# Two-layer graph network: layer two gathers 391 dense chunks of edges, and reads its 410 columns through ScalarE copies

## The diff under test

Layer two's chunks are no longer padded: the sorted edges are cut into 391 chunks of 128 regardless of buckets (the last has 80), in 79 groups of five, and only these are gathered. The 410 columns remain: each is a pair of a chunk and a bucket that has edges in it, so a chunk over a border between buckets has two columns, and one column has keys only for its own bucket's edges.

- `rank_parts` replaces layer two's end of `rank_count`. It finds each column's bucket and chunk and packs its PSUM offset, its slot in the ring and the group that must have landed into one number; these are unpacked on one partition.
- `decode` yields the row for each column and place; TensorE adds the columns of one chunk together (four transposes, a copy by ScalarE, four products of 391 columns, placed among the last five groups of layer one), and VectorE copies the sum into `row_of`.
- SyncE counts landed groups in order, in `landed`, after the z table is stored.
- ScalarE loads each group's slots into registers, waits until the group that the last of its five columns needs has landed, and copies each column's chunk from its slot in the ring to one of 30 stages. TensorE reads the stage.
- GpSimd waits for `staged` where it waited for `nhot_used` in layer two.

The diff, without the declarations and the lines that only take parts of the old code away:

```diff
@@ -46,6 +46,13 @@
 GROUPS_BEFORE = [sum(GROUPS[:s]) for s in range(NSORT)]
 COLS_BEFORE = [sum(COLS[:s]) for s in range(NSORT)]
 WIDEST = max(CHUNKS)
+DENSE = -(-N_EDGES // P)
+DENSE_GROUPS = -(-DENSE // GROUP[LAST])
+DENSE_END = N_EDGES - (DENSE - 1) * P
+LATER_PARTS = BUCKETS[LAST] - 1
+assert CHUNKS[LAST] == DENSE + LATER_PARTS
+NQ = -(-CHUNKS[LAST] // P)
...
 LEAST_LAG = 4
 BATCH = 8
 BATCH_BUFS = 2
...
+        chunk_of_part = scratch[:, free:free + NQ * DENSE].rearrange("p (q c) -> p q c", c=DENSE)
+        free += NQ * DENSE
+        part_row_turned = scratch[:, free:free + NQ * P].rearrange("p (q n) -> p q n", n=P)
+        stage = scratch[:, 0:STAGES * D].rearrange("p (k d) -> p k d", d=D)
         first_hot = chunk_flat[:, 0:3 * BATCH_BUFS * FIRST * BATCH].rearrange(
             "p (k u w b) -> p k u w b", k=3, u=BATCH_BUFS, w=FIRST)
...
@@ -293,27 +322,38 @@
 
             return range(g * GROUP[s], min((g + 1) * GROUP[s], CHUNKS[s]))
 
+        def fetched(s, g):
+
+            return range(g * GROUP[s], min((g + 1) * GROUP[s], DENSE)) if s == LAST else members(s, g)
+
+        def fetch_groups(s):
...
             l, gg = int(s == LAST), (GROUPS_BEFORE[s] if s < LAST else 0) + g
-            same = [(t, h) for t in range(NSORT) if (t == LAST) == (s == LAST) for h in range(GROUPS[t])][:gg + 1]
-            return sum(16 * len(members(t, h)) for n, (t, h) in enumerate(same) if n % RING_L[l] == gg % RING_L[l])
+            same = [(t, h) for t in range(NSORT) if (t == LAST) == (s == LAST) for h in range(fetch_groups(t))][:gg + 1]
+            return sum(16 * len(fetched(t, h)) for n, (t, h) in enumerate(same) if n % RING_L[l] == gg % RING_L[l])
 
         def used_up_to(s, g, lag):
 
             l, gg = int(s == LAST), (GROUPS_BEFORE[s] if s < LAST else 0) + g - lag
             if gg < 0:
                 return CHUNKS_BEFORE[LAST] if s == LAST else 0
-            t = s if l else max(t for t in range(LAST) if GROUPS_BEFORE[t] <= gg)
-            return CHUNKS_BEFORE[t] + members(t, gg if l else gg - GROUPS_BEFORE[t])[-1] + 1
+            if l:
+                first_free = (g - RING_L[1] + 1) * GROUP[s] + LATER_PARTS
+                return min(CHUNKS[s], max(first_free, (gg + 1) * GROUP[s]))
+            t = max(t for t in range(LAST) if GROUPS_BEFORE[t] <= gg)
+            return CHUNKS_BEFORE[t] + members(t, gg - GROUPS_BEFORE[t])[-1] + 1
...
@@ -393,6 +433,13 @@
                     for q in range(Z_BUFS):
                         sp.wait_ge(z_stored[q], 32 * (-(-(2 * stored - q) // Z_BUFS)))
                     sp.sem_inc(z_parts, 1)
+            for g in range(DENSE_GROUPS):
+                if ends_layer(LAST, g):
+                    for i, _ in enumerate(fetched(LAST, g)):
+                        sp.wait_ge(got_last[1][i], 16)
+                else:
+                    sp.wait_ge(got[1][ring_group(LAST, g)], gathered_by(LAST, g))
+                sp.sem_inc(landed, 1)
             for g in range(0, NBANK, 2):
                 sp.wait_ge(out_ready, g + 1)
                 a0, a1 = groups[g]
...
@@ -423,14 +470,17 @@
                         pool.wait_ge(z_odd, min(TILES, EARLY_TILES + g * (TILES - EARLY_TILES) // EARLY_GROUPS))
                     elif s == LAST and g == RING_L[1]:
                         pool.wait_ge(z_parts, 2)
-                    if used:
+                    if used and s == LAST and g >= RING_L[1]:
+                        pool.wait_ge(staged, used)
+                    elif used:
                         pool.wait_ge(nhot_used, used)
-                    for i, k in enumerate(members(s, g)):
+                    for i, k in enumerate(fetched(s, g)):
+                        n = DENSE_END if s == LAST and k == DENSE - 1 else P
                         place = gathered_of[s][:, ring_group(s, g) * GROUP[s] + i]
-                        landed = got_last[s == LAST][i] if ends_layer(s, g) else got[int(s == LAST)][ring_group(s, g)]
+                        arrived = got_last[s == LAST][i] if ends_layer(s, g) else got[int(s == LAST)][ring_group(s, g)]
                         pool.indirect_dma_start(
-                            place if s == LAST else place.rearrange("p j d -> p (j d)"), None, z_table if s == LAST else h_table,
-                            bass.IndirectOffsetOnAxis(ap=row_of[s][:, k:k + 1], axis=0)).then_inc(landed, 16)
+                            place[0:n, :] if s == LAST else place.rearrange("p j d -> p (j d)"), None, z_table if s == LAST else h_table,
+                            bass.IndirectOffsetOnAxis(ap=row_of[s][0:n, k:k + 1], axis=0)).then_inc(arrived, 16)
 
         @block.scalar
...
+
+            act.wait_ge(parts_turned, 1)
+            nc.scalar.copy(part_row_turned.rearrange("p q n -> p (q n)"), ps[:, 7, 0:NQ * P]).then_inc(turned_read, 1)
 
...
+            for g in range(GROUPS[LAST]):
+                _, slots = nc.values_load_multi_w_load_instructions(
+                    slot_off[0:1, g:g + 1, 0:GROUP[LAST]].rearrange("p g i -> p (g i)"),
+                    engines=[mybir.EngineType.Activation], min_val=0, max_val=(RING_SLOTS - 1) * D,
+                    skip_runtime_bounds_check_because="a slot is a chunk modulo the ring")
+                act.wait_ge(landed, act.value_load(landed_need[0:1, g:g + 1], min_val=1, max_val=DENSE_GROUPS))
+                for i, k in enumerate(members(LAST, g)):
+                    if k >= STAGES:
+                        act.wait_ge(nhot_used, CHUNKS_BEFORE[LAST] + k + 1 - STAGES)
+                    nc.scalar.copy(stage[:, k % STAGES, :], gathered_rows[:, bass.ds(slots[i], D)]).then_inc(staged, 1)
+
             act.wait_ge(self_added, 13)
             act.wait_ge(nhot_used, sum(CHUNKS))
...
@@ -605,6 +669,52 @@
                 member_f = member_flat[:, 0:BUCKETS[s] * cols]
                 running_f = spare[0:EP, 0:BUCKETS[s] * cols]
                 return l, cs, row, low_i[:, cs], t0[:, cs], t1[:, cs], member_f, running_f
+
+            def rank_parts(adjust, count, lower, row_end):
+
+                s, nb = LAST, BUCKETS[LAST]
+                need_i, begin, upto, le_scr = need_i_all[:, 0:nb], need_f_all[:, 0:nb], upto_all[:, 0:nb], le_scr_all[:, 0:nb]
+                own(V.tensor_copy(begin, tot_ps[:, 0:nb]))
+                own(V.tensor_tensor_scan(upto, begin, begin, 0.0, ALU.add, ALU.bypass))
+                V.tensor_scalar(part_late[:, :], iota_f[0:1, 1:1 + RING_L[1]], float(GROUP[s] * P),
+                                upto_all[0:1, EARLY_PAIRS - 1:EARLY_PAIRS], ALU.mult, ALU.is_gt)
+                V.tensor_tensor(begin, upto, begin, ALU.subtract)
+                own(V.tensor_copy(need_i, upto))
+                own(V.tensor_scalar(need_i, need_i, 7, None, ALU.logical_shift_right))
+                V.tensor_scalar(part_of[:, :], part_late[:, :], 1.0, None, ALU.add).then_inc(part_ready, 1)
+                own(V.scalar_tensor_tensor(upto, need_i, 1.0, iota_f[:, 0:nb], ALU.add, ALU.add))
+                for q in range(NQ):
+                    last = V.tensor_scalar(le_scr, upto, pidx[:, q:q + 1], 0.0, ALU.is_le, ALU.add,
+                                           accum_out=bucket_of[:, q:q + 1])
+                    own(last)
+                V.tensor_tensor(part_chunk[:, :], pidx[:, 0:NQ], bucket_of[:, 0:NQ], ALU.subtract)
+                own(V.tensor_scalar(is_late[:, 0:NQ], bucket_of[:, 0:NQ], float(EARLY_PAIRS), None, ALU.is_ge))
+                V.tensor_scalar(part_slot_i[:, :], part_chunk[:, :], float(SLOT_MUL), None, ALU.mult)
+                V.tensor_scalar(part_group_i[:, :], part_chunk[:, :], float(GROUP_MUL), None, ALU.mult)
+                own(V.scalar_tensor_tensor(bucket_of[:, 0:NQ], is_late[:, 0:NQ], -float(EARLY_PAIRS), bucket_of[:, 0:NQ],
+                                           ALU.mult, ALU.add))
+                V.tensor_scalar(part_slot_i[:, :], part_slot_i[:, :], MOD_SHIFT, None, ALU.logical_shift_right)
+                own(V.tensor_scalar(part_group_i[:, :], part_group_i[:, :], MOD_SHIFT, None, ALU.logical_shift_right))
+                own(V.scalar_tensor_tensor(part_packed[:, :], part_slot_i[:, :], -float(RING_SLOTS), part_chunk[:, :],
+                                           ALU.mult, ALU.add))
+                own(V.scalar_tensor_tensor(part_packed[:, :], part_packed[:, :], 16.0, bucket_of[:, 0:NQ], ALU.mult, ALU.add))
+                V.scalar_tensor_tensor(part_packed[:, :], part_group_i[:, :], 2048.0, part_packed[:, :],
+                                       ALU.mult, ALU.add).then_inc(bucket_of_ready, 1)
+
+                own(V.scalar_tensor_tensor(adjust, iota_f[0:EP, 0:nb], float(P), lower, ALU.mult, ALU.add))
+                own(V.tensor_tensor(adjust, adjust, need_f_all[0:EP, 0:nb], ALU.add))
+                own(V.scalar_tensor_tensor(adjust, adjust, -1.0, count, ALU.add, ALU.add))
+                own(V.tensor_tensor(adjust, adjust, row_end, ALU.subtract))
+                dve.wait_ge(bucket_row_done, s + 1)
```

(56 more changed lines are left out.)

58 lines of the change are left out of this document (34 added, 24 removed).

## The program it belongs to

```python
h = relu(layernorm(x))
# layer one: sum over edges, then a two-layer perceptron
neigh = segment_sum(h[src], dst)
x = x + relu(relu(((1 + eps) * h + neigh) @ W1 + b1) @ W2 + b2)
h = relu(layernorm(x))
# layer two: one weight matrix for each of 16 relations
weights = einsum("rb,bio->rio", coefficients, bases)
msg[e] = h[dst[e]] @ weights[edge_type[e]]
x = x + h @ w_self.T + scatter_add(msg, src)
```

## Baseline

| | |
|---|---|
| three executions, us | 1229.85, 1219.78, 1228.46 |
| median, us | 1228.46 |
| profiled execution, us | 1222.58 |
| its span, us | 1220.8 |
| mean granted TensorE clock, share of full | 0.831 |
| busy: TensorE, VectorE, ScalarE, GpSimd | 74%, 59%, 31%, 69% |

### One profiled run, no edit

One profiled execution on the slowest core, in us unless ns is written; L12 is line 12 of the kernel. 1 busy time (PEld: TensorE's weight loads), 2 busy tenths in 40 slices (PEclk: granted clock), 3 DMA queues, 4 the chain that ended last, 5 costly groups with the idle time before them and its releaser, 6 DMA issues. The chain is left out here.

```text
span 1220.8 us, 13163 instructions
## 1 busy us (share of the span) xinstructions
PE 899.8 (74%) x3799; PEld 572.3 (47%) x3799; DVE 721.2 (59%) x2171; ACT 372.7 (31%) x945; POOL 836.4 (69%) x833
## 2 busy tenths in 40 slices
PE   4786757978763899999969998966666655555555
PEld 2443324534331476776744433844444444444444
DVE  8895568857478899999965433743332323232232
ACT  7444313635310488888824432000000000000001
POOL 0177757877777777777760375777777777777774
PEclk9677877989885899999998999976667677777777
DMA  4444323443342343434423898111211112111122
GB/s 101 125 129 114 105 55 108 126 117 102 107 105 77 83 128 105 140 106 117 125 68 103 268 300 288 51 52 53 53 53 53 53 52 54 53 52 54 52 54 85
DMA packets 50307, 122.86 MB, mean 101 GB/s; under 512 B 16156, under 2 KB 27021, under 8 KB 47487
## 3 DMA queue, kind: packets, MB, share of 16 engines
q0 software_dynamic: 33088, 67.82, 20.7%
q1 hardware_dynamic: 16382, 51.85, 13.6%
q10 hardware_dynamic: 770, 2.37, 0.6%
HBM read 71.86 MB, written 50.10 MB: 100 GB/s over the span
## 5 line engine op out<-in xcount | busy, mean ns | idle before, releaser
L431 POOL DMA_INDIRECT gathered<-h_table,row_of x416 | 445.5, 1071 | 187.9 <-issue 119.4
L431 POOL DMA_INDIRECT gathered<-z_table,row_of x410 | 388.3, 947 | 183.1 <-issue 120.1
L1022 PE MATMUL ps<-node_hot,gathered 128*128 128x250 f32 x820 | 280.8, 513 | 163.7 <-DMA gathered<-z_table,row_of 163.7
L826 DVE TENSOR_SCALAR node_hot<-iota_f,key_of 128x250 f32<-128x250 f32 x410 | 153.3, 378 | 293.3 <-PE ps L1022 284.7
L1022 PEld LDWEIGHTS ps<-node_hot,gathered 128*128 128x128 f32 x820 | 208.8, 263 | 235.3 <-issue 199.8
L1026 PE MATMUL ps<-node_hot,gathered 128*128 128x506 bf16 (+1 forms) x1248 | 243.8, 350 | 70.5 <-DMA gathered<-h_table,row_of 47.2
L1026 PEld LDWEIGHTS ps<-node_hot,gathered 128*128 128x128 bf16 x1248 | 125.8, 103 | 174.6 <-issue 109.7
L505 ACT ACTIVATE place_val_b<-place_hot,code_b 125x128 f16<-125x128 f16 x400 | 174.0, 519 | 102.6 <-DVE place_hot L747 102.4
L497 ACT ACTIVATE scratch<-scratch,code_b 125x208 f16<-125x208 f16 (+1 forms) x328 | 114.4, 430 | 180.0 <-DVE scratch L772 180.0
L552 ACT COPY spare<-ps 128x500 f32<-128x500 f32 (+1 forms) x7 | 3.1, 565 | 453.5 <-PE ps L1022 453.5
L992 PE MATMUL ps<-scratch,place_val_a 125*128 125x410 f16 x400 | 138.5, 346 | 2.7 <-DVE scratch L757 2.6
(11 more groups left out here) (175 smaller groups left out, 544.2 us busy)
## 6 DMA issues: line engine op xcount, KB each, us to landing
z_table<-spare SPq DMA_DIRECT2D x50, 448.0 KB
z_table<-zeros_z SPq DMA_DIRECT2D x19, 896.0 KB
gathered<-h_table,row_of POOLq DMA_INDIRECT x416, 2.6
gathered<-z_table,row_of POOLq DMA_INDIRECT x410, 2.5
z_table<-spare SPq DMA_DIRECT2D x50, 52.0 KB
z_table<-zeros_z SPq DMA_DIRECT2D x19, 104.0 KB
h_table<-gathered SPq DMA_DIRECT2D x1, 1092.0 KB
w_table<-spare SPq DMA_DIRECT2D x2, 512.0 KB, 7.5
```

The lines of the kernel that those rows point to most:

```text
L431: pool.indirect_dma_start(place if s == LAST else place.rearrange("p j d -> p (j d)"), None, z_table if s == LAST else h_table, bass.Indir ...
L826: V.tensor_scalar(node_hot_of[s][:, k % HOTS[s], :], (iota_f if s == LAST else iota_h)[:, 0:WIDE[s]], key_of[s][:, k:k + 1], None, ALU.is_ ...
L1022: last = T.matmul(psf[:, bass.ds(offs[i], WIDE[s])], rows, node_hot_of[s][:, k % HOTS[s], :], start=False, stop=False, skip_group_check=True)
```

## Measured

The edit saved 0.61% of the run time.

The changed kernel took 1216.86 us (median of 18 runs), the kernel before 1222.62 beside it: a ratio of 0.9939 [0.9915, 0.9963], that is -7.5 us, between -10.4 and -4.5. The forecast was -9.1, 1216 us, and "within 1%" the likeliest class. (By the medians the two lie 5.8 and 13.6 us apart; the ratios are the comparison's own.) One run of each kernel took about 1,510 us and is not in the first ratio. The profiled execution took 1215.46 us with a span of 1213.4 (before: 1222.58 and 1220.8).

A forecast was written before the change was run, and what follows sets the result against it. The prediction took GpSimd's issuing of gathers, 1.252 us each, to bound layer two. Its terms, -17.5 - 0.6 + 4.1 + 4.9 = -9.1 us, put on the average of 1225.2, gave 1216 us, range 1207 to 1228.

The forecast's parts named there:

- within 1%: Whole kernel: outcome class of a change under one per cent, 12 us, either way; chance 0.56.
- A: Whole kernel: the forecast itself, sum of all terms -9.1 us, 1216 us; chance 0.52.
- B: Rival: added work costs least, beside gathers before 640 us and at full clock for the end; about -13, 1212; chance 0.25.
- Gathers, -17.5: Layer two's second stretch falls from 355 gathers to 341: 14 x 1.252 = -17.5 us.
- z stage, -0.6: Storing z: five gathers fewer compete with the stores, between 0 and -1.25 us, taken -0.6.
- e5's rival: Seven early tiles: early gathers slow z's stores, whole table ready 2.5 us later, gain 7 us or less; no chance given.
- Ranking, +2.5: VectorE before layer two's sort: more small operations 1.2 us and unpacking 1.3, 2.5 us passed to the sort's end.
- Decoding, transposes, products, +1.6 after the cover: Layer one's end: decoding +0.6, transposes 1.0, products 2.8 us; with ranking, net +4.1 after waits swallow 2.84.
- the cover: Layer one's end: TensorE's waits for the last gathers, 2.84 us, were to swallow part of the added work.
- The end, +4.9: After the last gather lands: ten columns lie open, 6.4 - 0.72 - 0.80 = +4.9 us, between 2.7 and 6.6.
- ScalarE, 0: Layer two's copies and register loads: at most 4.0 us a group against 6.26 for five gathered chunks, costing nothing.
- D: Rival: ScalarE's loads, waits and copies bound layer two; at 5.7 us a group, 1256 us; chance 0.06.

The follow-up runs named there:

- e1: Kernel before without the last gather in each of 14 groups of layer two's second stretch; 1210.33 against 1224.16 us, 0.9878.
- e5: Changed kernel with seven early tiles of z instead of six, so 60 gathers in the first stretch; 1202.74 us, 0.9778.
- e10: Changed kernel with seven early tiles and the last six chunks counted singly, without shifting chunks; 1202.06 us, 0.9794.
- e11: Changed kernel with seven early tiles instead of six, run once more; 1203.87 us, 0.9821.
- e6: Kernel before with seven early tiles instead of six, 60 gathers in the first stretch instead of 55; 1220.29 us, 0.9964.
- e2: Kernel before with 50 more dependent VectorE operations ahead of layer two's sort; 1235.46 against 1224.16 us, 1.0104.
- "A" rows: Rows of the table of stretches for traces of the changed kernel, as it is or with an edit; no single time.
- "B" rows: Rows of the table of stretches for traces of the kernel before, as it is or with an edit; no single time.
- e3: Changed kernel without the comparisons, transposes, products and copies for row columns at layer one's end; 1211.26 us, 0.9906.
- e8: Changed kernel as it is, timed and profiled again; 1211.22 against 1224.83 us, 0.9868.
- e4: Changed kernel with chunks moved four places, short group first, last five chunks counted singly and awaited by column; 1208.04 us, 0.9875.
- e9: Kernel before as it is, timed again; 1225.57 us, 1.0011.

## Review

### Why the prediction was right, point by point

The direction, the class and the range held, and the two largest terms of A came out near the forecast; where others did not, they fell on the gain's side, towards B. By its own terms:

- **Gathers, -17.5:** -17.2 alone (e1), -16.4 in the profiled pair, -17.2 between the means of three executions each (443.4 and 426.2). Right, and counted rightly: the five that left the first stretch saved nothing.
- **z stage, -0.6:** too small, though no run isolates it. With 50 early gathers it took 107.7, 105.7 and 105.7 us to the restart (mean 106.4), with 55 108.3 (mean of four): -1.9, past the bound of -1.25 that I took from the DMA engines' busy time. That it is the gathers is not shown. SyncE's wait for the stored table, about 0.9 us ahead of the restart, ends 104.8 to 106.9 us after the first product of z with 50, 107.0 to 107.8 with 55. With seven tiles, where the gathers also start some 4 us later, it ends at 109.9 and 109.5 in e5 and e10, but at 106.7 and 106.8 in e11 and e6, with 59 gathers started by then. So e5's rival, a later table, came true in two of these four.
- **Ranking, +2.5:** +2.54 in the profile, about 2.0 at the end of the sort; e2 shows that such work passes to there, and most of it to the sums.
- **Decoding, transposes, products, +1.6 after the cover:** this step failed. Each piece had the size forecast but for decoding (read of the sort to the first node matrix: 627.77 - 623.88 = 3.89 us, no longer than before). But sort to sums took 16.5 us on average in the seven "A" rows that hold this work, and 17.6 in the four "B" rows other than e2. I had counted 2.84 us of waits as the cover; e3 shows 4.96 with the work taken out. The first reading of layer one's sums, before and after:

```profile
638.88 3.80 DVE L901 COPY scratch<-ps 128x500 f32<-128x500 f32 x7 [8.18 <-PE ps L1026]
640.91 3.80 DVE L1010 COPY scratch<-ps 128x500 f32<-128x500 f32 x7 [2.11 <-PE ps L1136]
```

In the four "B" rows the sums are read 254.8 to 255.9 us after the ranking begins, though the sort is read anywhere from 236.2 to 239.6: they follow layer one's last gather, 3.2 to 3.5 us after its start, and an earlier sort only makes TensorE's waits longer (2.5 to 5.1 us in all). In the changed kernel with its ranking as it is (after, e5, e8, e11) it is 256.0 to 256.7. So ranking and this work together cost 256.5 - 255.4 = +1.1 us (e3: 255.9), where +4.1 was forecast and the sums were to be read "some 4 us later". A cover read in one execution, behind one sort, was too small.

- **The end, +4.9:** 7.97 - 3.4 = +4.5, and e4 takes 4.2 away. The chosen pace was near: 0.64 us a column, 0.60 measured.
- **ScalarE, 0:** right. 1.57 us a group against a bound of 4.0 and a point of 5.21. D needed 5.7. In the prediction the Trainium skill, Runtime: NRT & Kernel Launch, Instruction fetch mechanics, stood for an estimate of 1.2 us of register loads a group; here the six registers take 0.54 + 0.29 = 0.83 us, in part beside copies. That page of the Trainium skill speaks of loads from HBM; these are from on-chip memory, and the measurement decides. The trace of the kernel before already had such loads, on TensorE (line 1008, a median of 0.34 us), which the prediction took as not shown.

Summed by what the rows show: -17.2 - 1.9 + 1.1 + 4.5 = -13.5 us, which is B's -13 rather than A's -9.1, with B's reason (work beside gathers) for layer one and not for the end. The two comparisons of the same pair gave -7.5 and -16.2, either side of it, and their intervals do not meet. That the first lies only 1.6 us from the forecast is thus in part luck. What lies between the two is in part the perceptron between layer one's sums and z: it took 14.8 to 20.7 us, in both kinds of kernel. Between the profiled executions the spans differ by -7.4 (before and after) and -16.5 (e9 and e8); the perceptron gives +2.8 of the first and -4.2 of the second, 6.9 of the 9.1 between them. The windows of the changed kernel, with length, busy time of five engines, granted clock, DMA share and GB/s, first its profiled execution, then the same program in e8:

```profile
645.00:650.00 5.00, 4.23 (x14) 2.69 (x14) 2.74 (x11) 0.98 (x2) 0.00 (x0) 0.50 0.00 0
650.00:655.00 5.00, 4.23 (x14) 2.69 (x14) 2.87 (x12) 2.03 (x5) 0.00 (x0) 0.50 0.01 2
```

```profile
645.00:650.00 5.00, 2.88 (x12) 1.47 (x12) 3.84 (x8) 0.68 (x1) 0.00 (x0) 1.00 0.00 0
650.00:655.00 5.00, 3.46 (x20) 2.34 (x20) 4.43 (x18) 2.98 (x7) 0.00 (x0) 1.00 0.00 0
```

A clock of 0.50 is the level of 1.2 GHz, 1.00 that of 2.4. At 0.50 sums to z took 19.8 us, at 1.00 14.8: 5.0 us, as much as most terms of the sum. The same program shows both, so the change alone does not set it. Whether it accounts for all of the distance between the two comparisons stays open: only profiled executions show the clock by stage. The six runs of e8 alone lie at 1200.8 and 1201.4 (two) and between 1211.2 and 1214.4 (four).

### What to carry to other kernels

Count what is saved only in the stretch that sets the end; gathers taken out of a stretch that ends in a wait for something else buy nothing until more work is let into it (here one constant: 0.978 to 0.982 instead of 0.987 to 0.994). When units are packed more densely, look again at every threshold that was set for the padded ones, and at the last group, where whatever is counted in groups lies open. A cover is read from more than one execution, or by taking the work out.

### What was not expected of the hardware

- The granted clock from 645 to 655 us stood at 0.50 in one execution and at 1.00 in another of the same program, worth 5.0 us. TensorE had stood still for the same 1.94 us just before, in both.
- Loading one register on ScalarE from on-chip memory took 0.28 us, 0.53 from one load to the next, and one load of five registers 0.54 (e10 and the changed kernel): five loads one by one cost 2.6 us where they lie open.
- Five ScalarE copies of 128 columns take 1.10 us, not 5 x 0.294 = 1.47: each begins 0.20 us after the one before.
